# Scaling K by decays on GpSimd, R on VectorE, and all decay products at once, in a two-layer RWKV block

**Trace summary.** How to read it: one execution, slowest core, us unless ns; L and a number is a source line. 1 busy time by engine, 2 the same in 40 slices (tenths; PEclk the granted TensorE clock), 3 DMA queues, 4 the chain that set the end, 5 groups by cost and what they waited for, 6 DMA issues and landing times.

```text
span 1255.8 us, 13948 instructions
## 1 busy us (share of the span) xinstructions
PE 1135.1 (90%) x5232; PEld 803.4 (64%) x5232; DVE 694.3 (55%) x1135; ACT 307.4 (24%) x470; POOL 297.2 (24%) x196
## 2 busy tenths in 40 slices
PE   4968999989999899989999899998999899998947
PEld 3754777548864587647875487645866487746824
DVE  3257535774376743875466743766448743565341
ACT  1133114321332103421142203321044201421011
POOL 1244101442042310441014320432105410241000
PEclk9887999979999889999999799998999889996868
DMA  9000000000000002100002000000000000000000
GB/s 364 9 1 0 1 1 1 1 0 0 0 0 0 1 1 97 68 1 1 1 34 98 3 1 1 1 17 0 0 0 0 17 1 1 1 5 14 1 0 17
DMA packets 4768, 23.74 MB, mean 19 GB/s; under 512 B 560, under 2 KB 1200, under 8 KB 2544
## 3 DMA queue, kind: packets, MB, share of 16 engines
q1 hardware_dynamic: 4720, 23.08, 4.9%
HBM read 20.98 MB, written 2.10 MB: 18 GB/s over the span
## 4 chain that ended last, share of the span: by engine, by line
PE 63%; DVE 23%; issue 11%; ACT 2%; DVEq 0%; DMA 0%; POOLq 0%; POOL 0%; SPq 0%
PE PT L483 10%; PE EX L590 9%; PE PO L607 8%; PE PO L492 8%; PE PM L532 5%; PE EX L577 5%; PE PM L492 4%; DVE KB L859 3%; PE PM L483 3%; DVE QB L877 3%; DVE RD L886 2%; PE PT L556 2%; DVE MX L810 2%; DVE RB L857 2%; PE PO L483 2%
## 5 line engine op out<-in xcount | busy, mean ns | idle before, releaser
L941 DVE TENSOR_TENSOR ST<-EX,CONST 128x512 f32<-128x512 f32 x128 | 88.5, 691 | 185.9 <-PE EX L590 183.2
L241 POOL TENSOR_TENSOR MX<-MX,XA 128x1024 f32<-128x1024 f32 x40 | 86.8, 2171 | 248.7 <-DVE MX L832 248.7
L269 POOL TENSOR_TENSOR PR<-RB,KB 128x512 f32<-128x512 f32 x80 | 110.1, 1388 | 114.1 <-DVE WT L861 63.0
L577 PE MATMUL EX<-PR,CONST 128*128 128x512 f32 x160 | 95.7, 697 | 35.9 <-DVE QB L877 22.8
L607 PE MATMUL PO<-ST,RB 128*32 128x128 f32 (+1 forms) x896 | 123.3, 285 | 0.0
L590 PE MATMUL EX<-VT,SQ 32*128 32x128 f32 x768 | 115.1, 294 | 0.0
L590 PEld LDWEIGHTS EX<-VT,SQ 32*128 32x128 f32 x768 | 100.4, 199 | 18.8 <-issue 12.8
L877 DVE TENSOR_TENSOR QB<-EX,VB 128x512 f32<-128x512 f32 x112 | 77.1, 688 | 63.6 <-PE EX L577 61.1
L263 POOL TENSOR_TENSOR PR<-RB,KB 128x512 f32<-128x512 f32 x16 | 23.3, 1475 | 342.9 <-ACT RB L353 342.9
L607 PEld LDWEIGHTS PO<-ST,RB 128*32 128x32 f32 (+1 forms) x896 | 93.1, 117 | 16.2 <-DVE ST L941 3.4
L832 DVE SCALAR_TENSOR_TENSOR MX<-PM,VEC,SX 128x256 f32<-128x256 f32 x160 | 68.8, 479 | 58.9 <-PE PM L532 57.1
(11 more groups left out here) (116 smaller groups left out, 1735.7 us busy)
## 6 DMA issues: line engine op xcount, KB each, us to landing
Wk<-squares SPq DMA_DIRECT2D x2, 1024.0 KB, 7.6
Wv<-squares SPq DMA_DIRECT2D x2, 1024.0 KB, 7.4
Wr<-squares SPq DMA_DIRECT2D x2, 1024.0 KB, 8.4
Wg<-squares SPq DMA_DIRECT2D x2, 1024.0 KB, 9.5
Wo<-squares SPq DMA_DIRECT2D x2, 1024.0 KB, 11.9
Wfk<-squares SPq DMA_DIRECT2D x2, 1024.0 KB, 12.6
Wfr<-squares SPq DMA_DIRECT2D x2, 1024.0 KB, 13.5
Wfv<-squares SPq DMA_DIRECT2D x2, 1024.0 KB, 14.4
```

What stands on the lines that cost most here:

```text
L241: nc.gpsimd.tensor_tensor(mx[:, :, :, :], mx[:, :, :, :], XA[:, :, :, 1:T + 1], ALU.add).then_inc(s["mixed"], 1)
L269: nc.gpsimd.tensor_tensor(o[:, :].rearrange("p (k t s) -> p k t s", t=h, s=h), r.unsqueeze(3).broadcast_to(shape), k.unsqueeze(2).broadcas ...
L577: last = nc.tensor.matmul(EX[c % 2][:, :], HEAD, PR[BUFFER[c]][:, :], start=True, stop=True)
L941: nc.vector.tensor_tensor(ST[t % NST][:, :, :], EX[(NCH + t) % 2][:, :].rearrange("p (c j) -> p c j", c=C // 2), hmask, ALU.mult).then_inc ...
```

**Timings so far.**

| quantity | value |
|---|---|
| time, median of 3 runs | 1270.58 us (1243.88 to 1276.55) |
| time of the profiled execution | 1257.63 us |
| its span | 1255.8 us |
| mean granted TensorE clock | 0.917 of full speed |
| TensorE matmul busy | 1135.1 us (90%) |
| VectorE (DVE) busy | 694.3 us (55%) |
| ScalarE (ACT) busy | 307.4 us (24%) |
| GpSimd (POOL) busy | 297.2 us (24%) |
| chain that ended last | TensorE 63%, VectorE 23%, issue 11%, ScalarE 2% |

**Computes.**

```python
w = jnp.exp(-jnp.exp(time_decay + jnp.tanh(xw @ td_w1) @ td_w2)).reshape(b, l, h, s_)
r = (xr @ Wr.T).reshape(b, l, h, s_)
k = (xk @ Wk.T).reshape(b, l, h, s_)
v = (xv @ Wv.T).reshape(b, l, h, s_)
...
def step(s, rkvw):
    r_t, k_t, v_t, w_t = rkvw
    a = k_t[..., :, None] * v_t[..., None, :]
    out = jnp.einsum('bhi,bhij->bhj', r_t, u * a + s)
    s = a + w_t[..., :, None] * s
    return (s, out)
...
x1 = x + og * g @ Wo.T
...
rr = jax.nn.sigmoid(xr2 @ Wfr.T)
kk = jnp.square(jax.nn.relu(xk2 @ Wfk.T))
return x1 + rr * (kk @ Wfv.T)
```

**Change tried.** K's multiplies move from VectorE to GpSimd, each put ahead of a certain product chunk (levels 0 to 4) or behind the last chunk (levels 5 and 6). VectorE makes the decay products of all seven levels in a row ahead of R's level 0 and then only scales R. The one semaphore of a level becomes three. `CH_END` is {-1: 2, 0: 3, 1: 5, 2: 9, 3: 17}.

```diff
+        SCALE_KEY_BEFORE = {0: [0], CH_END[-1]: [1], CH_END[0]: [2], CH_END[1]: [3], CH_END[2] + 3: [4]}
...
+            def scale_key(n, i):
+                h = 1 << i
+                wr = pairs(wt(i))[1]
+                nk = U // (2 * h)
+                if i == 0:
+                    pool.wait_ge(s["decay_done"], n + 1)
+                    pool.wait_ge(s["k_copied"], n + 1)
+                else:
+                    pool.wait_ge(s["k_scaled"], n * LEVELS + i)
+                    pool.wait_ge(s["weights_scaled"], n * LEVELS + i)
+                    pool.wait_ge(s["halves_copied"], n * 2 * LEVELS + 2 * i)
+                if 0 <= i - 2 < PAIR_LEVELS:
+                    pool.wait_ge(s["product_ready"], n * NCH + CH_END[i - 2])
+                if i == 6:
+                    pool.wait_ge(s["kt_ready"], n * 2 * len(ORDER) + 2)
+                nc.gpsimd.tensor_tensor(halves(KB[(i + 1) % 3][:, :], h)[0], halves(KB[i % 3][:, :], h)[0],
+                                        wr.unsqueeze(2).broadcast_to([P, nk, h]), ALU.mult).then_inc(s["k_scaled"], 1)
...
                     if i >= 1 and c == CH_END[i - 1]:
-                        pool.wait_ge(s["scaled"], n * LEVELS + i)
+                        pool.wait_ge(s["r_scaled"], n * LEVELS + i)
+                        pool.wait_ge(s["k_scaled"], n * LEVELS + i)
                         pool.wait_ge(s["halves_copied"], n * 2 * LEVELS + 2 * i)
...
+                    if c in SCALE_KEY_BEFORE:
+                        for level in SCALE_KEY_BEFORE[c]:
+                            scale_key(n, level)
...
                 products(n, True, at, NCH)
+                scale_key(n, 5)
+                scale_key(n, 6)
...
@@ copy_halves on ScalarE
-                    act.wait_ge(s["scaled"], n * LEVELS + i)
+                    act.wait_ge(s["r_scaled"], n * LEVELS + i)
+                    act.wait_ge(s["k_scaled"], n * LEVELS + i)
...
@@ tile on TensorE
-                    pe.wait_ge(s["scaled"], n * LEVELS + 4)
+                    pe.wait_ge(s["k_scaled"], n * LEVELS + 4)
...
-                pe.wait_ge(s["scaled"], (n + 1) * LEVELS)
+                pe.wait_ge(s["r_scaled"], (n + 1) * LEVELS)
+                pe.wait_ge(s["k_scaled"], (n + 1) * LEVELS)
...
+            def scale_weights(n):
+                dve.wait_ge(s["decay_done"], n + 1)
+                for i in range(LEVELS):
+                    wl, wr = pairs(wt(i))
+                    nc.vector.tensor_tensor(wt(i + 1), wl, wr, ALU.mult).then_inc(s["weights_scaled"], 1)
+                    dve.wait_ge(s["weights_scaled"], n * LEVELS + i + 1)
...
@@ scale_level on VectorE
                 if i == 0:
-                    dve.wait_ge(s["decay_done"], n + 1)
-                    dve.wait_ge(s["k_copied"], n + 1)
+                    scale_weights(n)
                     dve.wait_ge(s["r_copied"], n + 1)
...
-                step(nc.vector.tensor_tensor(halves(RB[(i + 1) % 4][:, :], h)[1], halves(RB[i % 4][:, :], h)[1],
-                                             wl.unsqueeze(2).broadcast_to([P, nk, h]), ALU.mult))
-                step(nc.vector.tensor_tensor(halves(KB[(i + 1) % 3][:, :], h)[0], halves(KB[i % 3][:, :], h)[0],
-                                             wr.unsqueeze(2).broadcast_to([P, nk, h]), ALU.mult))
-                nc.vector.tensor_tensor(wt(i + 1), wl, wr, ALU.mult).then_inc(s["scaled"], 1)
+                nc.vector.tensor_tensor(halves(RB[(i + 1) % 4][:, :], h)[1], halves(RB[i % 4][:, :], h)[1],
+                                        wl.unsqueeze(2).broadcast_to([P, nk, h]), ALU.mult).then_inc(s["r_scaled"], 1)
```

More of the change, by code:

```diff
@@ L30 @@
 ORDER = [PAIR_LEVELS, LEVELS, 5, 6]
-VEC_FIRST, VEC_LAYER, VEC_TILE = 49, 12, 74
+VEC_FIRST, VEC_LAYER, VEC_TILE = 41, 12, 60
 XT = B * E
@@ L173, in build @@
             k_copied v_copied r_copied g_done decay_done
-            scaled halves_copied product_ready pairs_summed pairs_used part_ready pairs_joined
+            r_scaled k_scaled weights_scaled halves_copied product_ready pairs_summed pairs_used part_ready pairs_joined
             vt_ready vt_copied kt_ready kt_copied kv_ready kv_masked carry_used applied state_done
@@ L844, in scale_level @@
                 if i == 0:
-                    dve.wait_ge(s["decay_done"], n + 1)
-                    dve.wait_ge(s["k_copied"], n + 1)
+                    scale_weights(n)
                     dve.wait_ge(s["r_copied"], n + 1)
                 else:
-                    dve.wait_ge(s["scaled"], n * LEVELS + i)
+                    dve.wait_ge(s["r_scaled"], n * LEVELS + i)
                     dve.wait_ge(s["halves_copied"], n * 2 * LEVELS + 2 * i)
@@ L853, in scale_level @@
                     dve.wait_ge(s["product_ready"], n * NCH + CH_END[i - 2])
-                if i == 6:
-                    dve.wait_ge(s["kt_ready"], n * 2 * len(ORDER) + 2)
-                step(nc.vector.tensor_tensor(halves(RB[(i + 1) % 4][:, :], h)[1], halves(RB[i % 4][:, :], h)[1],
-                                             wl.unsqueeze(2).broadcast_to([P, nk, h]), ALU.mult))
-                step(nc.vector.tensor_tensor(halves(KB[(i + 1) % 3][:, :], h)[0], halves(KB[i % 3][:, :], h)[0],
-                                             wr.unsqueeze(2).broadcast_to([P, nk, h]), ALU.mult))
-                nc.vector.tensor_tensor(wt(i + 1), wl, wr, ALU.mult).then_inc(s["scaled"], 1)
+                nc.vector.tensor_tensor(halves(RB[(i + 1) % 4][:, :], h)[1], halves(RB[i % 4][:, :], h)[1],
+                                        wl.unsqueeze(2).broadcast_to([P, nk, h]), ALU.mult).then_inc(s["r_scaled"], 1)
             def use_pairs(n, lo, hi):
@@ L946, in tile @@
                         dve.wait_ge(s["carry_used"], n + 1)
-                        dve.wait_ge(s["scaled"], (n + 1) * LEVELS)
+                        dve.wait_ge(s["weights_scaled"], (n + 1) * LEVELS)
                         chain(nc.vector.tensor_tensor(rows, rows, dec, ALU.mult))
```

**Forecast.** It took the chain of waits to follow TensorE for 63% and VectorE for 23%, with levels 4 to 6 in VectorE's part. A 30 us gain against 22 us of loss gave minus 8 us: 1263 us, range 1238 to 1284.

**Outcome.** Run time went up by 3.1%.

The changed kernel takes 1290.9 us (median of 4 runs, 1277.94 to 1291.28) where the kernel before takes 1262.34 us beside it. The ratio is 1.031, with a 95% interval of 1.018 to 1.044: slower, by some 28 us at the medians, though the interval leaves open whether by more than 2%.

The account below looks back on a forecast made before the run.

Parts of the forecast that it names:

- both terms of the sum: The two terms against the change, at level 0 and at product 5: together 3.2 us, in seven tiles 22 us.
- Level 3's wait: GpSimd scales K of level 3 before product 5, waiting for ScalarE's copies behind Relu and Square: plus 1.8 us.
- Level 0: VectorE's seven decay products ahead of R take turns with GpSimd: R's first result 2.3 us later, level 1 returns 0.9.
- Levels 4 to 6: K's multiplies and decay products leave VectorE's part of the path there: 3.7 us a tile saved, 30 us in all.
- the decay product of 0.97 us: Behind K's multiply of level 4 on VectorE: a 16-element product said to wait for GpSimd's 1.51 us product.
- The way to a slower kernel that I had named: Turn-taking holds VectorE at every small decay product and delays product 5 further: 7 us a tile against 3 saved, about 1297.

**Why the prediction was wrong.**

I forecast 1263 us, which was 8 us less than the 1270.6 then measured for the kernel before. The changed kernel took 1290.9, above the range of 1238 to 1284, and the kernel before took 1262.3 beside it; the ratio is 1.031 (1.018 to 1.044). Both places at which time was lost had been named, but both terms of the sum were too small: level 0 by some 30 us and the wait at product 5 by some 12. Below, sums are over the tiles of one trace, whose spans differ by 33.7 us, and a stretch runs between the same two instructions in both kernels.

**The main cause.** GpSimd works its instructions in order, and K's multiply of level 3, whose result GpSimd itself first reads ahead of product 12, was put ahead of product 5. It needs ScalarE's copies of level 2, and these stood behind Relu and Square of the feed-forward. In the tile read, GpSimd stood idle 14.8 us at that multiply. TensorE then idled up to 2.4 us a tile for product 5 (15.7 us over seven tiles), and in four of the seven tiles its next 6 us ran at a granted clock of 0.50 to 0.83. In the trace the stretch with product 5 is 24.2 us longer over seven tiles. With only ScalarE's copies moved ahead of Relu, and GpSimd's order as changed, the kernel took 1246.5 us, 1.2% less than the kernel before; with only the multiply moved behind product 8 it took 1250.0 us, level with it. Both edits take 24.1 us out of that stretch, and the rest of what they gain, 13 to 21 us, is a higher granted clock in stretches of unchanged work. The loss around level 0, below, is larger in the trace and stays in both.

**Level 3's wait (forecast: plus 1.8 us a tile).** The mechanism was right and named, the size was half: 24.2 us over seven tiles is 3.5 a tile. I had the multiply at 1.1 to 1.5 us; beside VectorE it took 1.97. And I counted the gap alone, not the clock behind it: where the clock fell, TensorE's next ten matmuls took 1.6 to 1.7 us more than at full clock behind such a gap (4.56 us), 6.6 us over the four tiles. With the wait added alone to the kernel before, without the multiply, the gap was 1.19 us, the clock stayed full, and the stretch lost only 1.3 us a tile.

**Level 0 (forecast: plus 2.3, less 0.9 at level 1).** Here the forecast failed most in size: the two stretches around it lost 23.3 and 16.3 us over all tiles, against some 10 forecast. R's first result came 5.8 us later after the start of the normalisation (10.41 against 4.65 us), not 2.3. The seven decay products took 6.55 us in a row, the first four 1.3 to 1.7 each, as each waited for one of GpSimd's instructions of about 1.5 us. What I left out is that the rest of GpSimd's longer run then falls on the four multiplies behind the weighting: 4.46 us against 1.67. The Trainium skill, page SBUF — State Buffer, section "SBUF: two separate sides", says that a GpSimd instruction that reads SBUF and a VectorE instruction with two SBUF inputs exclude each other for the whole instruction, whichever starts first. The trace agrees: a decay product of 64 columns took 1.42 us here, as long as those of 256 and 128, and one of 16 columns 0.18 us once GpSimd was idle. In the kernel before, with K left on VectorE and only the decay products made at once, the row took 4.62 us and the kernel 1.3% longer.

How much of the outcome is level 0's is not settled. With the decay products put back behind R's multiplies, the stretch of level 0 fell by 28 us in sum, and the kernel still took 1288.8 us, since K's multiply of level 3 then waited for VectorE's decays and TensorE's gap at product 5 grew to 5.2 us. With K's multiply of level 3 behind product 8 as well it took 1250.9 us, no less than with that multiply moved alone: 20.8 us came back in the next piece of the feed-forward.

**Levels 4 to 6 (forecast: minus 3.7 us a tile).** About right: minus 21.0 us in seven stretches, 3.0 a tile. One premise was misread: the decay product of 0.97 us that I called one of 16 elements writes 32 columns (level 5's writes 16). That it waited stands, as one of 64 columns took 0.22 us on average in the kernel before.

**The sum.** Forecast were 22 us of loss and 30 of gain. The trace of the changed kernel has 65 us of loss in the four stretches from normalisation to gate and 21 of gain in the next. The other stretches, with 10.3 us less, make it 33.7. The way to a slower kernel that I had named, at 1297 us, had both mechanisms, with 7 us lost a tile and 3 saved; it lost 9.3 and saved 3.0.

**What stays open.** With the copies moved ahead of Relu the trace still has 39.5 us more than before in the two stretches around level 0; 22.3 us come back at levels 4 to 6, and 26.6 in the stretch from the carried-state matmul to the head means, where the work is the same (417.1 us before, 390.5 there). This last part is clock: such a stretch of the same 353 matmuls took 50.0 us at a granted clock of 1.00 and 58.0 us at 0.85 within the changed kernel itself. So the comparison with the kernel before holds some 27 us that neither mechanism explains. Why the clock in it is higher in one kernel than in another was not found. It does not simply follow the wait at product 5: the kernel with the longest gap there spent 398.8 us in these stretches, the changed kernel 411.5.

**What to carry to other kernels.**

An instruction moved to another engine's in-order queue brings its waits with it, and all that stands behind it waits too: put it ahead of the first instruction that needs its result, not as early as its buffers allow, and look at what its inputs stand behind on their own engine. Where two engines take turns, a row of small instructions is priced by the other engine's instructions, not by its own columns (1.42 us for 64 columns here). Moving either one can move the collision on to the neighbour, as it did here. In a stretch that TensorE bounds, a gap can cost the slower matmuls behind it as well, here 1.6 to 1.7 us behind 2.3 to 2.4 in four tiles of seven.

**What the runs showed of the hardware.**

- One added wait that costs its stretch 9 us left the kernel 1.0% faster (0.985 to 0.995), with a mean granted clock of 0.930 to 0.943 against 0.907 to 0.922. Gaps of TensorE are not simply lost time here.
- Behind a gap of 1.19 us the granted clock stayed at 1.00; behind 2.42 us it was 0.58, then 0.77; but behind 2.31 and 2.32 us it fell to 0.50 in two tiles and behind 2.32 us it stayed at 1.00 in two others of the same execution. Behind the gap of 5.23 us the next two matmuls ran at 0.50 (1.2 GHz).
- VectorE's and GpSimd's multiplies of two SBUF tensors alternated one by one while both had work: four decay products and four GpSimd instructions ended within the same 6 us, and the last three decay products, with GpSimd idle, took 0.2 us each.
